# Sixteen attention groups: loop body written out, and the reciprocal of a group's denominators moved to a later slot

**Trace summary.** The page is one execution under the profiler, slowest core; times in us unless marked ns, Lnnn a source line. Parts: engine busy times, 40 slices in busy tenths (PEclk is TensorE's granted clock), DMA queues, the critical chain, the costliest instruction groups (busy, mean ns, idle before and its releaser), DMA issues.

```text
span 762.3 us, 15535 instructions
## 1 busy us (share of the span) xinstructions
PE 668.4 (88%) x4660; PEld 314.1 (41%) x4660; DVE 608.3 (80%) x1261; ACT 374.2 (49%) x725; POOL 151.9 (20%) x218
## 2 busy tenths in 40 slices
PE   2998887968999999799987999699999998776997
PEld 2964434533343333243332443234343323573443
DVE  6568888989898978598985998688798954556887
ACT  2510002551277757477765777477677786420000
POOL 4070112651021111122110222021222121300000
PEclk9999998995599989899996999899999999855999
DMA  8000000353101101101011011101011023110011
GB/s 282 5 0 0 1 0 0 130 174 110 36 10 52 39 16 51 44 13 51 33 25 48 19 37 51 34 21 48 19 39 51 5 63 117 29 41 0 1 55 55
DMA packets 34082, 34.41 MB, mean 45 GB/s; under 512 B 9952, under 2 KB 24544, under 8 KB 34016
## 3 DMA queue, kind: packets, MB, share of 16 engines
q1 hardware_dynamic: 34016, 33.50, 14.6%
HBM read 22.11 MB, written 10.75 MB: 43 GB/s over the span
## 4 chain that ended last, share of the span: by engine, by line
PE 58%; DVE 13%; SPq 11%; issue 7%; DMA 6%; ACT 3%; POOL 1%; DVEq 1%; ACTq 0%; POOLq 0%
PE bank L1136 14%; PE bank L1033 13%; PE bank L1117 11%; SPq L398 8%; PE bank L1104 8%; DVE pmax L900 5%; DMA den<-y_sb 4%; PE bank L990 3%; ACT prob L691 3%; SPq L418 2%; PE bank L982 2%; PE bank L1100 2%; DVE stats L723 2%; PE bank L1043 1%; DVE prob L849 1%
## 5 line engine op out<-in xcount | busy, mean ns | idle before, releaser
L900 DVE TENSOR_REDUCE pmax<-bank 128x1 f32<-128x512 f32 (+2 forms) x576 | 359.7, 681 | 56.1 <-PE bank L1104 53.1
L691 ACT ACTIVATE prob<-bank 128x512 f32<-128x512 f32 x576 | 310.3, 605 | 160.1 <-PE bank L1117 157.6
L1104 PE MATMUL bank<-stack_k,stack_q 48*128 48x128 bf16 (+2 forms) x1280 | 211.9, 280 | 8.9 <-DVE pmax L900 6.6
L1117 PE MATMUL bank<-stack_q,stack_k 50*128 50x512 bf16 (+3 forms) x768 | 192.3, 340 | 28.1 <-issue 16.1
L1136 PE MATMUL bank<-prob,v_st 128*32 128x512 f32 (+3 forms) x1536 | 170.4, 517 | 0.5 <-POOL prob L597 0.5
L597 POOL TENSOR_SCALAR_AFFINE_SELECT prob<-prob 128x512 f32<-128x512 f32 x128 | 79.4, 638 | 395.2 <-ACT prob L691 395.2
L1104 PEld LDWEIGHTS bank<-stack_k,stack_q 48*128 48x128 bf16 x1280 | 91.8, 99 | 86.6 <-DVE pmax L900 52.4
L1033 PE MATMUL bank<-xnt_all,ews 128*128 128x512 f32 x256 | 118.3, 620 | 8.0 <-DVE acc_odd L813 4.5
L1117 PEld LDWEIGHTS bank<-stack_q,stack_k 50*128 50x128 bf16 x768 | 57.0, 95 | 165.5 <-ACT prob L691 131.2
L1033 PEld LDWEIGHTS bank<-xnt_all,ews 128*128 128x128 f32 x256 | 50.0, 199 | 70.5 <-issue 57.5
L626 ACT COPY xnt<-bank 128x512 f32<-128x512 f32 x24 | 14.0, 585 | 96.0 <-PE bank L982 95.9
(11 more groups left out here) (92 smaller groups left out, 400.2 us busy)
## 6 DMA issues: line engine op xcount, KB each, us to landing
parts_dram<-parts SPq DMA_DIRECT2D x16, 384.0 KB, 3.5
stack_q<-parts_dram SPq DMA_DIRECT2D x32, 96.0 KB
stack_k<-parts_dram SPq DMA_DIRECT2D x32, 96.0 KB
x_sb<-x SPq DMA_DIRECT2D x4, 512.0 KB, 6.3
stack_q<-parts_dram SPq DMA_DIRECT2D x32, 64.0 KB
stack_k<-parts_dram SPq DMA_DIRECT2D x32, 64.0 KB
y_dram<-y_sb SPq DMA_DIRECT2D x64, 32.0 KB
y_sb<-y_dram SPq DMA_DIRECT2D x8, 256.0 KB, 2.9
```

What stands on the lines that cost most here:

```text
L691: nc.scalar.activation(prob[:, s % N_PBUF, :], st_ps[s % N_RING][:], ACT.Exp, scale=SCALE).then_inc(exp_done, 1)
L900: ins = nc.vector.tensor_reduce(pmax[:, j, qt:pieces[-1][0] + 1:step, c:c + 1], work[w][:].rearrange("p (a t) -> p a t", t=tiles * P), AX. ...
L1104: ins = nc.tensor.matmul(work[w][:, col:col + tiles * P], stack_q[r][rows, j // 2, qt * P:(qt + 1) * P], stack_k[r][rows, j // 2, k0 * P:( ...
L1117: ins = nc.tensor.matmul(st_ps[s % N_RING][:, col:col + w], stack_k[r][rows, j // 2, kt * P:(kt + 1) * P], stack_q[r][rows, j // 2, q:q + ...
```

**Old kernel.**

| | before |
|---|---|
| time, median of 3 (lowest, highest) | 766.2 us (758.92, 768.15) |
| the profiled execution's own time | 765.14 us |
| its span | 762.3 us |
| PE busy | 668.4 us, 88% |
| DVE busy | 608.3 us, 80% |
| ACT busy | 374.2 us, 49% |
| POOL busy | 151.9 us, 20% |
| mean granted TensorE clock | 0.915 |
| chain that ended last: PE, DVE, SPq, issue, DMA | 58%, 13%, 11%, 7%, 6% |

**Computes.**

```python
def _L0_attn_ref(x, Wq_down, Wk_down, Wv_down, Wq_up_c, Wq_up_e, Wk_up_c, Wk_up_e, Wv_up, Wc):
    ...
    scores = jnp.einsum('bhqd,bhkd->bhqk', q, k) * scale
    causal = jnp.tril(jnp.ones((t, t), dtype=bool))
    scores = jnp.where(causal[None, None], scores, -jnp.inf)
    att = jax.nn.softmax(scores, axis=-1)
    y = jnp.einsum('bhqk,bhkd->bhqd', att, v)
    y = y.transpose(0, 2, 1, 3).reshape(b, t, c)
    return y @ Wc
...
x = L0_attn_x
x = x + 0.5 * _L0_ffn_ref(_layernorm(x, axis=-1), ...)
x = x + _L0_attn_ref(_layernorm(x, axis=-1), ...)
x = x + 0.5 * _L0_ffn_ref(_layernorm(x, axis=-1), ...)
```

**Patch.** The three-group loop is gone on all five engines: groups 1 to 15 are written out one after another, with the same instructions in each. And in groups 1 to 14 VectorE takes the reciprocal of the group before after slot 25 of 36, where it did so after slot 18.

```diff
-LOOPS = 4
+INVERT_SLOT = 25
...
 # SyncE and GpSimd
             group(0, 0, first=True)
-            with sp.Fori(0, LOOPS) as it:
-                for r in (1, 2, 3):
-                    group(N_RING * it + r, r % N_RING)
-            for n in range(N_RING * LOOPS + 1, N_GROUP):
+            for n in range(1, N_GROUP):
                 group(n, n % N_RING)
...
 # ScalarE, and TensorE in the same way
             group(0, 0, 0, first=True)
-            with act.Fori(0, LOOPS) as it:
-                for r in (1, 2, 3):
-                    group(N_RING * it + r, r % N_RING, it + r // N_RING)
-            for n in range(N_RING * LOOPS + 1, N_GROUP):
+            for n in range(1, N_GROUP):
                 group(n, n % N_RING, n // N_RING)
...
 # VectorE
                     for d, i in units_beside(s):
                         if in_range(n + d, i):
                             maxima_unit(n + d, (r + d) % N_RING, i)
-                    if s == N_SLOT // 2 and not first and not last:
+                    if s == INVERT_SLOT and not first and not last:
                         invert(n - 1)
...
-            with v.Fori(0, LOOPS) as it:
-                for r in (1, 2, 3):
-                    group(N_RING * it + r, r % N_RING)
-            for n in range(N_RING * LOOPS + 1, N_GROUP):
+            for n in range(1, N_GROUP):
                 group(n, n % N_RING)
```

More of the change, by code:

```diff
@@ L606, in _ @@
             group(0, 0, first=True)
-            with pool.Fori(0, LOOPS) as it:
-                for r in (1, 2, 3):
-                    group(N_RING * it + r, r % N_RING)
-            for n in range(N_RING * LOOPS + 1, N_GROUP):
+            for n in range(1, N_GROUP):
                 group(n, n % N_RING)
```

**Estimate beforehand.** The prediction took TensorE to bound the kernel in attention. Its terms, 16.1 + 3 + 6.5 = 25.6 us, took 766.2 to about 740 us, range 728 to 752, with 0.84 for faster by over 2%.

**Outcome.** Run time went down by 3.9%.

| | before | changed |
|---|---|---|
| time, median (lowest, highest) | 762.56 us (758.06, 768.15), 4 runs | 733.14 us (730.85, 734.94), 4 runs |
| ratio to before, 95% interval | | 0.9609 (0.9526 to 0.9693) |
| the profiled execution: its time, its span | 765.14, 762.3 us | 734.94, 733.2 us |
| PE, DVE, ACT busy | 668.4, 608.3, 374.2 us | 654.3, 608.8, 372.5 us |
| mean granted TensorE clock | 0.915 | 0.931 |

The work is the same: VectorE and ScalarE are busy as long as before. TensorE is busy 14 us less for the same 4660 matmuls, since fewer of them ran at the lower clock.

A forecast was written before the change was run, and what follows sets the result against it.

The forecast's parts named there:

- The two causes: In the attention loop, TensorE's jump back (16.1 us of pauses plus 3 us) and the reciprocal's wait for den (6.5 us).
- Two terms: Summands of the forecast gain: slower TensorE clock behind the jumps, 3 us, and VectorE's wait for den, 6.5 us.
- the second gain: VectorE's wait for den in nine groups, 8.1 us, of which 80%, 6.5 us, would return with the reciprocal seven slots later.
- TensorE bounds attention, and the code already written out shows the pace, 25.6 us a group: Attention: TensorE busy 28.1 of 29.0 us written out; 25.6 us a group everywhere would gain over 35 us.
- The three pauses of 5.20, 5.26 and 5.68 us at the jump go, 16.1 us: TensorE's three loop jumps in attention: pauses waiting for nothing the profile shows, together 16.1 us, vanish when written out.
- The slower clock behind a jump, 1 us each, 3 us: TensorE behind each jump runs some microseconds at granted clock 0.50, partly hidden; estimated 1 us a jump, 3 us.
- The reciprocal's wait for the denominators (den), 80% of 8.1 us, 6.5 us: VectorE waits for den in nine groups, 8.1 us, and TensorE behind it; 80% taken as returned, 6.5 us.
- The strongest way to the other side was the clock: TensorE without pauses granted 0.88 throughout: twelve groups 355 us, kernel 776 us; any slower result had chance 0.03.
- The two gains add up: Gains from jumps gone and from the later reciprocal sum in full: 16.1 + 3 + 6.5 = 25.6 us.
- The wait for den goes because the reciprocal moves: VectorE's reciprocal seven slots later finds den long landed; 6.5 us of the wait returned.
- Nothing new ends on the later store of the reciprocal: The store moves later but stays ahead of the second load of maxima, which waits until near slot 28; no cost.

**Why the prediction was right, and where it missed.**

The forecast was 740 us with a range of 728 to 752 and 84% for a gain of over 2%; the kernel takes 733.1 us, ratio 0.961. The direction and the two causes were right. Two terms were too small, and the whole of the second gain was credited to the later slot, though the written-out code brings most of it without the slot.

**The main cause is TensorE's own jump back.** With TensorE's loop alone written out, all other loops kept and the reciprocal at slot 25, the kernel took 733.33 us; with all loops kept and the same slot 755.93 us. That is 22.6 us for three jumps, of the 29.4 us by which the medians of the changed kernel and the one before differ. With one jump put back into the changed kernel, over six groups, it took 739.96 us, 6.8 us more, and the one group that held the jump took 33.3 us where its neighbours took 26.0. Its neighbours inside the loop were no slower than in straight code, so the cost is the jump's and not the loop's. With the reciprocal at slot 25 the other four engines' loops cost nothing that shows: 733.33 us with them, 733.14 us in the changed kernel.

**Step by step.**

- *TensorE bounds attention, and the code already written out shows the pace, 25.6 us a group.* Right in kind, and 0.4 us too short. It came from 29.0 us for 274 matmuls and a group of 242, which is the count of weight loads; the same kind of stretch reads 246 matmuls for one group, and that gives 26.0 us. It served only the low end of the range. The twelve groups now take 25.99 us each on average (229.18 to 541.09 us), with TensorE busy 24.9 us and the granted clock at 1.00 throughout. Before they took 345.4 us in all, now 311.9.
- *The three pauses of 5.20, 5.26 and 5.68 us at the jump go, 16.1 us.* Right, they are gone. At such a pause TensorE waits for nothing that the profile's waits show, and ScalarE and VectorE stand still with it. The Trainium skill, on its page "Runtime: NRT & Kernel Launch" under "Instruction fetch mechanics", says that instructions are fetched ahead only in sequence and that a taken jump to a target outside the two pages it holds has to fetch that page before execution goes on. The traces agree: a pause at every jump of TensorE, 5.2 to 6.1 us in four kernels, none where the same code runs straight on. They show the fetches too. A DMA queue of kind "instruction" carried 46, 46 and 47 packets of 16 KB in the three kernels in which TensorE jumps three times, 42 with one jump and 36 in the four kernels with none, whatever the other engines did. At each of seven jumps (three in the kernel before, three with the loops kept and the later slot, the one put back) a packet came 0.2 to 0.7 us ahead of the pause and the next 2.7 to 3.0 us into it; in straight code such packets came 12 to 16 us apart, with no pause. Why the pause lasts beyond the second packet, no run takes apart.
- *The slower clock behind a jump, 1 us each, 3 us.* Mis-sized. With the loops kept and the slot moved, TensorE ran behind the first pause at a granted clock of 0.64 on average for 7.7 us. In that kernel a group with a jump took 7.2 us more than one without; less the pause of 5.4 us on average that is 1.75 us a jump, 5.3 us in all.
- *The reciprocal's wait for the denominators (den), 80% of 8.1 us, 6.5 us.* Mis-sized, and again by a slower clock that was priced too low. The slot alone, all loops kept, gave 8.8 us by the medians (764.72 to 755.93), and 11.4 us by the traces of the looped groups (345.4 to 334.0). Twice the clock fell to 0.50 behind such a wait, and that costs more than the wait. In the second group it reads so (busy time by stretch; the granted clock is the third figure from the end):

```profile
271.00:273.00 2.00, 1.11 (x5) 0.44 (x5) 2.00 (x5) 1.20 (x3) 0.37 (x2) 1.00 0.08 12
273.00:275.00 2.00, 2.00 (x25) 1.01 (x28) 2.00 (x5) 1.33 (x4) 0.00 (x0) 0.93 0.00 0
275.00:277.00 2.00, 2.00 (x17) 0.77 (x13) 1.30 (x4) 0.97 (x2) 0.00 (x0) 0.50 0.00 0
```

  VectorE's reciprocal began at 270.93 us after 1.49 us of waiting for den; TensorE, short of a free bank, did 1.11 us of work in 2 us, and from 275 us on ran at 1.2 GHz. That group took 29.6 us instead of 26.0. With the reciprocal at slot 25, in four kernels, none of these twelve groups had such a fall unless it held a jump. On its page "TensorE: Matmul & The Clock Gate", under "HAM oscillation — how this bites in real kernels", the Trainium skill tells of a matmul kernel whose clock falls to the lower level again and again because it waits for DMAs; by this trace it happens here too, where VectorE's wait for a DMA passes on to TensorE, once at a wait of 1.49 us and once at one of 1.2 us.
- *The strongest way to the other side was the clock: 0.88 in a group without a jump, perhaps the price of a TensorE without pauses.* Its reading was the wrong way round. In that group the low clock came behind 1.06 us in which TensorE waited for a free bank, and with such waits and the jumps gone it was 1.00 in each of the twelve groups.
- *The two gains add up.* Near enough. The later slot alone gave 8.8 us, and TensorE's code written out on top of it 22.6 us, 31.4 us together. TensorE's code written out without the later slot gave 24.6 us (765.64 to 741.08), so each is worth about the same with or without the other, within the scatter.
- *The wait for den goes because the reciprocal moves.* This step failed. The wait had a second cure in the same diff, SyncE's code. In the loop SyncE has two short steps between two DMA issues, and its twelve loads of stacks take 10.38 us before den is issued; written out they take 8.64. With SyncE alone written out and nothing else changed the wait for den fell from 7.9 to 1.3 us (225 to 555 us) and the kernel took 758.77 us, near the 755.93 us of the later slot alone. With everything written out and the reciprocal left at slot 18 the wait was 3.0 us and the kernel took 735.93 us, a ratio of 0.961 to the kernel before, not to be told from the changed kernel's. That this did not spoil the forecast is luck: both cures were in the diff, and beside the written-out code the later slot adds nothing that the times resolve.
- *Nothing new ends on the later store of the reciprocal.* Right: SyncE now waits 70.9 us in all, twelve times, for the reciprocal, at most 6.4 us at a time, and no group is longer for it.

**Where 4.4 us of the 33.5 went.** The groups gained 33.5 us, the span 29.1. The part before them was 1.6 us and the part behind them 2.8 us longer in the execution profiled. No run isolated this; with the loops kept and slot 25 the last part took 189.4 us (752.0 less 562.6), as before (189.3), with everything written out at slot 18 192.1 us, as in the changed kernel. That speaks against the slot as its cause. Nor does it follow the writing out: with one jump of TensorE put back into the changed kernel the last part took 189.8 us, with SyncE alone written out 192.6 us. And the part ahead, whose code no edit touched, lies anywhere between 226.2 and 229.2 us in the eight traces. So differences of 2 or 3 us between single traces are not to be read, and the cause stays open.

**What to carry to other kernels.**

Count the loop jumps of the engine that bounds the stage: here each cost 7 us, 5.4 us of pause and the rest as a lower clock behind it, while the same jumps on the four other engines cost nothing. What SyncE's loop did cost was the pace of its issues inside the body, and that only where an engine waited for what it issued. A wait of about 1 us on VectorE can cost TensorE more than twice that when the clock falls behind it, so price a wait by the length of the whole group against its undisturbed neighbours. And when two edits of one diff both shorten the same wait, their gains do not add: price each alone, and then what is left for the second.

**What was not expected of the hardware.**

- A six-group loop body on TensorE paused as long at its one jump (5.91 us) as a three-group body at each of its three (5.2 to 5.7 us in the kernel before, up to 6.1 us with SyncE alone written out).
- Around a jump of TensorE the instruction queue moved two packets of 16 KB some 3 us apart, one just ahead of the pause and one in it, where straight code had one every 12 to 16 us.
- SyncE issued twelve DMAs in 10.38 us where the group number was a register and in 8.64 us where it was a constant, 0.145 us less for each.
- In the kernel before, the granted clock fell to 0.50 behind waits of VectorE for den of 1.49 and 1.2 us and not behind five others of 0.7 to 1.1 us; with TensorE alone written out and slot 18 it fell behind one of 0.9 us, and with SyncE alone written out behind one of 0.9 us and not behind one of 1.0 us. What decides it was not tested.
